# A hybrid block of attention, feed-forward layers and a state-space layer: ScalarE's order in the state-space steps

## The chip, the cores and the metric

The kernel runs on the 8 cores of one Trainium2 chip. Each core does its own share and none waits for another. The metric is device time in microseconds (us) of the slowest core, as a median over runs. PE is TensorE (matmuls), DVE is VectorE, ACT is ScalarE, POOL is GpSimd; each runs its instructions in the order of its own queue and waits on semaphores for the others.

## The reference

Sixteen sequences of 1024 rows of 256 values go through four residual layers, `x = x + f(layernorm(x))`: gated linear attention, a feed-forward, a state-space layer, and the same feed-forward again. The two that matter here, cut down:

```python
def _L0_ffn_ref(x, w_gate, w_up, w_down):          # 256 -> 704 -> 256, both layers
    gate = fp4_linear(x, w_gate)                    # x and w go to a grid of 8 magnitudes,
    y = fp4_linear(x, w_up)                         # in blocks of 16 with their own scale
    h = jax.nn.silu(gate) * y
    return fp4_linear(h, w_down)

def _selective_ssm(x, conv_w, conv_b, Win, b_in, Wout, b_out, A_log):   # N = 16
    xc = conv4(x, conv_w) + conv_b                  # 4 taps along the sequence
    proj = xc @ Win + b_in                          # delta, B (mean of pairs), C (mean of pairs)
    dA = jax.nn.softplus(delta) * -jnp.exp(A_log)
    A_bar = jnp.exp(dA)
    B_bar = B_bar_scale(A_bar, A) * B_in            # (A_bar - 1) / A, or a Taylor form
    _, h = jax.lax.associative_scan(combine, (A_bar, B_bar), axis=1)
    return C * h @ Wout + b_out
```

## The kernel before

A core holds two sequences, which are 16 tiles of 128 rows; they stay in SBUF from the first layer to the last. After the attention part, one loop runs over steps k = -3 to 40 (`step(k)` of each engine in `feed_forwards_and_state_space`), and every engine's queue is written out by hand in the order of that loop. Slots 0 to 15 are the tiles of the first feed-forward, slots 19 to 34 those of the second; slots 16 to 18 are a gap, since the second layer needs what the state-space layer adds.

A tile passes through the loop like this. ScalarE normalizes it (`f_t`), VectorE takes block maxima (`f_scale`) and reciprocals (`f_inverse`), GpSimd multiplies (`f_t`), ScalarE takes magnitudes (`f_magic`), VectorE rounds in two passes (`f_total`, `f_on_grid`) and writes two halves (`f_parts`). Two steps later TensorE transposes the halves, ScalarE copies them out (`f_xT`), TensorE multiplies by gate and up weights, ScalarE takes silu and VectorE the product h, which shares the next quantization; three steps on, TensorE transposes h in two pieces, ScalarE copies each (`f_hT` or, for every other tile, `w_magic`), TensorE multiplies by the down weights and VectorE adds to the residual. In one step the engines work on different tiles; a step in the second layer's steady stretch takes 7.13 us.

The state-space layer is threaded through the same steps. In steps 6 to 21 each tile is a head: VectorE takes its statistics (`f_s_bn`, `f_s_mv`), GpSimd turns them into a scale and a shift (`f_s_rstd`, `f_s_shift`), ScalarE normalizes (`f_s_norm`, `state_space_normalize`), TensorE transposes (`state_space_transpose`), and ScalarE copies that out (`f_s_normT`, `state_space_evict`). Every sequence is done in two halves of 512 rows, u = 0 to 3, at these steps (with `last_tile` = 4, 7, 12, 15):

| what | steps | on |
|---|---|---|
| first tap (`first_tap`, TAP_STEP) | 11, 15, 19, 23 | ScalarE |
| other taps (`fold_taps`), projection (PROJECT_STEP) | 12, 16, 20, 24 | VectorE, TensorE |
| LOG_STEP | 13, 17, 21, 25 | ScalarE |
| SOFT_STEP: decays, `soft` | 14, 18, 22, 26 | ScalarE, VectorE |
| scan (SCAN_STEP) | 15, 19, 23, 27 | VectorE |
| output of two pairs of tiles (PAIR_STEP) | 16, 17, 20, 21, 24, 25, 28, 29 | TensorE, VectorE |

Softplus is `max(delta, 0) + log(1 + exp(-|delta|))`: ScalarE takes the absolute value from PSUM (`state_space_projections`), an Exp and a Ln (`state_space_logarithms`), VectorE puts them together (`soft`), and ScalarE takes the decay by another Exp and a Square (`state_space_decays`). Exp and Ln share one table of activation functions, silu has another; ACT_TABLE_LOAD changes it. The other functions used need no change of table.

## Time and profile before

| | us |
|---|---|
| median of 3 runs | 466.63 |
| lowest, highest | 461.46, 467.81 |
| profiled execution | 461.72 |
| its span, core 7 (the slowest) | 459.8 |
| spans of the 8 cores | 449.9 to 459.8 |
| busy of core 7: PE, DVE, ACT, POOL | 359.9, 363.3, 277.1, 199.2 |

The profile page shows one execution on its slowest core. The span runs from the first to the last instruction of that core; what is outside it is 1.9 us. PEclk is the clock that the chip granted TensorE in a stretch, 1.00 being 2.4 GHz and 0.50 being 1.2 GHz. In a timeline, neighbouring instructions of an engine overlap by about 0.1 us, and the bracket behind an instruction tells how long the engine stood idle before it and what released it.

### The profile page before, as it was taken

The page shows a single profiled execution, that of the slowest core. Times are in us where ns is not written, and L with a number is a line of the kernel's source. Part 1 is how long each engine was busy: PE and PEld are TensorE (multiplying, and loading weights), DVE is VectorE, ACT ScalarE, POOL GpSimd, SP SyncE. Part 2 cuts the span into 40 slices and gives each one's busy share as a digit, 9 for nine tenths or more (in the row PEclk, how much of TensorE's full clock was granted, in tenths as well). Part 3 has the DMA queues.
Part 4 walks back from the last instruction along what each step waited for, and adds up shares of the span by engine and source line. Part 5 has one row for each costly group of instructions (what it writes and reads, how often), then busy time and mean ns, then how long its engine had stood idle before and what let it go on. Part 6 is the DMA issues. An engine that isn't in the chain of part 4 may idle for free. (4 is left out here: it accounts for less than half of the span.)

```text
span 459.8 us, 8771 instructions; the slowest of 8 cores (449.9 to 459.8 us)
## 1 busy us (share of the span) xinstructions
PE 359.9 (78%) x3089; PEld 235.6 (51%) x3089; DVE 363.3 (79%) x721; ACT 277.1 (60%) x602; POOL 199.2 (43%) x282
## 2 busy tenths in 40 slices
PE   1766787887567679999888797685687799999965
PEld 1442654646454346666545464352355566666643
DVE  1489679898769788999987978874799799999861
ACT  2312235453466768888797449757769766865531
POOL 2340426444245656776574325432136334563220
PEclk9957789999655989999989798788899999999997
DMA  6770000000000000000000000000000000000000
GB/s 112 171 210 2 0 3 1 4 1 1 2 0 0 2 1 1 2 1 1 2 1 1 0 2 0 2 0 0 2 0 8 18 23 3 25 23 24 24 24 24
DMA packets 9614, 8.31 MB, mean 18 GB/s; under 512 B 1873, under 2 KB 9314, under 8 KB 9570
## 3 DMA queue, kind: packets, MB, share of 16 engines
q1 hardware_dynamic: 9570, 7.74, 6.8%
q8 instruction: 25, 0.41, 0.4%
q14 instruction: 19, 0.16, 0.1%
HBM read 5.64 MB, written 2.10 MB: 17 GB/s over the span
## 5 line engine op out<-in xcount | busy, mean ns | idle before, releaser
L1226 PE MATMUL banks<-gateT,f_xT 128*128 128x192 f16 (+1 forms) x384 | 75.6, 348 | 31.4 <-ACT f_xT L1327 31.4
L1164 POOL TENSOR_TENSOR f_t<-f_t,f_inverse 128x960 f32<-128x960 f32 (+2 forms) x38 | 60.5, 1593 | 85.9 <-DVE f_inverse L1586 85.7
L1226 PE MATMUL banks<-upT,f_xT 128*128 128x512 f16 (+1 forms) x384 | 68.5, 319 | 0.0
L1226 PEld LDWEIGHTS banks<-gateT,f_xT 128*128 128x128 f16 x384 | 36.5, 106 | 62.4 <-ACT f_xT L1327 37.0
L1556 DVE SCALAR_TENSOR_TENSOR f_total<-f_magic,f_t 128x960 f32<-128x960 f32 (+2 forms) x38 | 39.3, 1034 | 24.9 <-ACT f_magic L1337 24.8
L1226 PEld LDWEIGHTS banks<-upT,f_xT 128*128 128x128 f16 x384 | 34.2, 101 | 17.1
L1529 DVE TENSOR_REDUCE f_scale<-f_t 128x60 f32<-128x960 f32 (+2 forms) x38 | 37.6, 990 | 4.0 <-ACT f_t L1368 1.5
L1571 DVE SCALAR_TENSOR_TENSOR f_on_grid<-f_magic,f_total 128x960 f16<-128x960 f32 (+2 forms) x38 | 37.9, 998 | 0.6
L1521 DVE SCALAR_TENSOR_TENSOR f_t<-banks,units,f_silu 128x704 f32<-128x704 f32 x32 | 28.1, 878 | 10.8 <-ACT f_silu L1356 10.7
L1327 ACT ACTIVATE f_xT<-banks 128x512 f16<-128x512 f16 x32 | 18.9, 589 | 27.0 <-PE banks L1220 27.0
L1337 ACT ACTIVATE f_magic<-f_t 128x960 f32<-128x960 f32 (+2 forms) x38 | 33.2, 873 | 3.0 <-POOL f_t L1164 2.7
L1209 PE MATMUL banks<-ident,f_parts 128*128 128x128 f16 x320 | 29.1, 223 | 7.3 <-ACT w_magic L1332 3.5
L1188 POOL TENSOR_TENSOR f_s_rstd<-f_s_mv,f_s_eps 128x1 f32<-128x1 f32 x16 | 13.1, 816 | 47.0 <-DVE f_s_mv L1562 46.9
L1356 ACT ACTIVATE f_silu<-banks,units 128x704 f32<-128x704 f32 x32 | 26.9, 842 | 7.7 <-PE banks L1226 7.6
L555 PE MATMUL banks<-qk 128*32 128x32 f32 x768 | 14.9, 211 | 16.8 <-DVE total L786 8.6
L1273 PE MATMUL banks<-downT,w_magic 128*128 128x256 f16 x176 | 25.3, 300 | 2.1 <-ACT w_magic L1345 2.1
L592 PE MATMUL banks<-normT,w_qkg 128*128 128x512 f32 x48 | 26.7, 689 | 0.0
L1209 PEld LDWEIGHTS banks<-ident,f_parts 128*128 128x128 f16 x320 | 21.2, 99 | 9.9 <-ACT w_magic L1332 4.1
L555 PEld LDWEIGHTS banks<-qk 128*32 128x32 f32 x768 | 10.6, 121 | 27.8 <-DVE total L786 14.0
L784 DVE TENSOR_TENSOR qk<-qk,total 128x256 f32<-128x256 f32 x48 | 20.0, 417 | 5.8 <-PE banks L555 4.2
L1273 PE MATMUL banks<-downT,f_hT 128*128 128x256 f16 x176 | 22.6, 279 | 2.1 <-ACT f_hT L1345 2.1
L472 POOL TENSOR_TENSOR residual<-norm,bo_all 128x1024 f32<-128x1024 f32 x4 | 9.4, 2354 | 33.5 <-DVE total L786 24.9
(191 smaller groups left out, 870.5 us busy)
## 6 DMA issues: line engine op xcount, KB each, us to landing
x_res<-L_attn_a_x SPq DMA_DIRECT2D x4, 512.0 KB, 10.5
out<-x_res SPq DMA_DIRECT2D x8, 256.0 KB, 2.2
w_rows<-L_ffn_w_down SPq DMA_DIRECT2D x1, 704.0 KB, 13.0
w_rows<-L_ffn_w_gate SPq DMA_DIRECT2D x1, 640.0 KB, 10.7
w_rows<-L_ffn_w_up SPq DMA_DIRECT2D x1, 640.0 KB, 11.5
w_qkg<-L_attn_a_Wq SPq DMA_DIRECT2D x1, 128.0 KB, 4.1
w_qkg<-L_attn_a_Wk SPq DMA_DIRECT2D x1, 128.0 KB, 4.6
w_qkg<-L_attn_a_Wg SPq DMA_DIRECT2D x1, 128.0 KB, 4.8
```

Source lines behind the costliest of these rows:

```text
L555: last = nc.tensor.matmul(small_ps[b * BASE:(b + 1) * BASE, (i * T + c) * BASE:(i * T + c + 1) * BASE], kn[:, t0:t0 + BASE], qn[:, t0:t0 + ...
L592: last = nc.tensor.matmul(proj_ps[:, bank, :], w_qkg[:, which, c], normT[:, c], start=c == 0, stop=c == DC - 1)
L1164: nc.gpsimd.tensor_tensor(t, t, broadcast(inverse[:, blocks].unsqueeze(2), [P, count, QBLOCK]), ALU.mult).then_inc(t_ready, 1)
L1209: last = nc.tensor.transpose(hT_ps[:, c - first], sides[:, o, at:at + P], ident16[:])
L1226: last = nc.tensor.matmul(out[:, first:end], xT[:, n % 2, c], w[:, side, wc, first:end], start=j == 0, stop=j == len(passes) - 1)
L1273: last = nc.tensor.matmul(y_ps, part, w, start=j == 0, stop=j == len(passes) - 1)
L1337: nc.scalar.activation(magic[:, cols], t_all[:, 1 - p, cols], ACT.Abs, scale=MAGIC).then_inc(magic_ready, 1)
L1356: nc.scalar.activation(silu[:, p], gate_ps, ACT.Silu, scale=units[:, 0:1]).then_inc(silu_ready, 1)
L1521: nc.vector.scalar_tensor_tensor(t[:, 0:inter], up_ps, units[:, 1:2], silu[:, r], ALU.mult, ALU.mult).then_inc(h_ready, 1)
L1529: nc.vector.tensor_reduce(scale[:, p, s], by_block(t[:, cols]), AX_X, ALU.max, apply_absolute_value=True).then_inc(peaks, 1)
L1556: nc.vector.scalar_tensor_tensor(total[:, past], magic[:, past], MAGIC, before[:, past], ALU.max, ALU.add).then_inc(summed, 1)
L1571: nc.vector.scalar_tensor_tensor(on_grid[:, past], magic[:, past], MAGIC, total[:, past], ALU.max, ALU.subtract).then_inc(rounded, 1)
```

## The change

No instruction is added or dropped; the order changes on three engines. On ScalarE:

- Exp and Ln of softplus go from the end of step LOG_STEP to the next step, behind `f_magic`. Their table is loaded at the end of LOG_STEP, behind everything else of that step.
- `f_s_norm` of a head goes from the end of its step to the next step, behind `f_magic` (and behind Exp and Ln there).
- The decays go from just ahead of silu to ahead of the copy `f_s_normT`; silu's table is loaded right behind them.
- `f_high` goes from the end of the step to right behind silu, and the first tap from the end of the step to right behind `f_high`.

On TensorE the transposes of a head go behind the last piece of gate and the first piece of up (`gate_done`). On VectorE `soft` goes from between the residual add and `f_scale` to behind `f_total`.

ScalarE, from the end of step 13 (LOG_STEP) into step 14 (SOFT_STEP). `w_rows` is the buffer of the 16x512 state-space values; L1421 and L1423 are Exp and Ln, L1433 and L1434 the decays. Before:

```order
L1368 ACTIVATE f_t<-x_res,f_shift,f_rstd 128x256
L1419 ACT_TABLE_LOAD
L1421 ACTIVATE w_rows<-w_rows 16x512
L1423 ACTIVATE w_rows<-w_rows 16x512
L1377 ACTIVATE f_high<-f_scale 128x120
L1382 ACTIVATE f_root<-f_squares,units 128x1
L1403 ACTIVATE f_s_norm<-x_res,f_s_shift,f_s_rstd 128x256
L1327 ACTIVATE f_xT<-banks 128x512
```

The same stretch now (L1419 and L1421 are now Exp and Ln, L1431 and L1432 the decays):

```order
L1462 ACT_TABLE_LOAD
L1325 ACTIVATE f_xT<-banks 128x512
L1330 ACTIVATE w_magic<-banks 128x1024
L1335 ACTIVATE f_magic<-f_t 128x960
L1419 ACTIVATE w_rows<-w_rows 16x512
L1421 ACTIVATE w_rows<-w_rows 16x512
L1403 ACTIVATE f_s_norm<-x_res,f_s_shift,f_s_rstd 128x256
L1431 ACTIVATE w_rows<-w_rows,f_decay_bias,f_a_neg 16x512
L1432 ACTIVATE w_rows<-w_rows,f_square_bias,f_square_scale 16x512
L1433 ACT_TABLE_LOAD
L1453 ACTIVATE f_s_normT<-banks 128x2x128
L1346 ACTIVATE w_magic<-banks 128x384
```

Exp, Ln and the head's norm no longer stand ahead of `f_xT`; they and the decays with silu's table now stand ahead of `f_s_normT` and of the second copy of h, behind which silu comes.

ScalarE, end of step 15 (TAP_STEP), now; before, `f_s_norm` stood between `f_high` and the taps (L1444, x2):

```order
L1356 ACTIVATE f_silu<-banks,units 128x704
L1361 ACTIVATE f_high<-f_scale 128x120
L1443 ACTIVATE f_s_conv<-f_s_normT,s_conv_b,s_tap 128x511 x2
L1325 ACTIVATE f_xT<-banks 128x512
```

The taps no longer stand behind a head's norm, which comes after `f_xT` now.

```diff
--- before.py
+++ after.py
@@ TensorE, feed_forward
                 wait_some(pe, h_ready, through(x - 1))
-                state_space_transpose(k)
                 project(x, gateT, gate_ps, BANK, inter)
                 project(x, upT, up_ps, 0, edge).then_inc(gate_done, 1)
-            else:
-                state_space_transpose(k)
+            state_space_transpose(k)
@@ ScalarE, feed_forward
+            state_space_logarithms(k)
+            state_space_normalize(k - 1)
             state_space_projections(k)
+            state_space_decays(k)
             state_space_evict(k)
...
-            state_space_decays(k)
             n = k - 2
             if live(n):
...
                 nc.scalar.activation(silu[:, p], gate_ps, ACT.Silu, scale=units[:, 0:1]).then_inc(silu_ready, 1)
+            if slot_live(k):
+                act.wait_ge(scale_ready, slots_through(k))
...
+                nc.scalar.activation(high[:, p, s], broadcast(scale[:, p, s].unsqueeze(2), [P, s.stop - s.start, 2]),
+                                     ACT.Identity).then_inc(high_ready, 1)
+            first_tap(k)
...
-            state_space_logarithms(k)
             if k + 3 >= tiles:
                 row_sums(k + 3)
-            if slot_live(k):
...
         def state_space_logarithms(k):
-            if k in LOG_STEP:
-                u = LOG_STEP.index(k)
-
-                nc.scalar.preload_act_table_set("natural_log_exp_and_others")
+            if k in SOFT_STEP:
+                u = SOFT_STEP.index(k)
                 act.wait_ge(evacuated, u + 1)
@@ ScalarE, state_space_decays
                 nc.scalar.activation(taylor, soft, ACT.Square, scale=square_scale[:], bias=square_bias[:]).then_inc(taylor_ready, 1)
+                nc.scalar.preload_act_table_set("silu_and_others")
@@ ScalarE, step
             feed_forward(k)
-            state_space_normalize(k)
-            first_tap(k)
+            if k in LOG_STEP:
+                nc.scalar.preload_act_table_set("natural_log_exp_and_others")
@@ VectorE, feed_forward
-            if k in SOFT_STEP:
...
             if now:
...
                                                ALU.max, ALU.add).then_inc(summed, 1)
+            if k in SOFT_STEP:
+                u = SOFT_STEP.index(k)
+                dve.wait_ge(log_ready, u + 1)
...
+                nc.vector.scalar_tensor_tensor(soft, s_ps[DELTA], b_neg[:], soft, ALU.max, ALU.add).then_inc(soft_ready, 1)
```

## Rows read from the trace of the kernel before

**Rows 1.** Stretches of the span, core 7: busy us of each engine, then granted clock (PEclk).

```profile
258.00:272.40 14.40, 12.52 (x69) 7.26 (x67) 13.53 (x24) 6.83 (x13) 5.40 (x7) 0.76 0.01 2
...
381.70:388.80 7.10, 6.86 (x61) 4.61 (x59) 6.33 (x11) 5.48 (x13) 2.54 (x5) 1.00 0.02 3
```

**Rows 2.** The chain that ended last, in order of time: start, us, engine, tile.

```profile
389.00 0.61 ACT f_xT L1327
...
396.12 0.61 ACT f_xT L1327
```

**Rows 3.** Timeline of ScalarE, steps 11 and 12: start us, us, instruction, [idle before <- releaser].

```profile
212.91 1.01 ACT L1337 ACTIVATE f_magic<-f_t 128x960 f32<-128x960 f32 x1
...
215.17 0.49 ACT L1345 ACTIVATE f_hT<-banks 128x384 f16<-128x384 f16 x1 [0.50 <-PE banks L1212]
...
218.30 1.50 ACT L1444 ACTIVATE f_s_conv<-f_s_normT,s_conv_b,s_tap 128x512 f32<-128x512 f32 x2
219.71 0.57 ACT L1327 ACTIVATE f_xT<-banks 128x512 f16<-128x512 f16 x1
```

**Rows 4.** Timeline of TensorE, step 11.

```profile
213.69 0.66 PE L1226 MATMUL banks<-gateT,f_xT 128*128 128x192 f16 x6
```

**Rows 5.** Timeline of ScalarE, steps 12 to 15.

```profile
228.59 0.60 ACT L1403 ACTIVATE f_s_norm<-x_res,f_s_shift,f_s_rstd 128x256 f32<-128x256 f32 x1 [1.62 <-POOL f_s_shift L1192]
...
235.05 1.28 ACT L1419 ACT_TABLE_LOAD   x1
...
237.00 0.63 ACT L1423 ACTIVATE w_rows<-w_rows 16x512 f32<-16x512 f32 x1
...
238.41 0.57 ACT L1327 ACTIVATE f_xT<-banks 128x512 f16<-128x512 f16 x1
...
243.49 0.49 ACT L1345 ACTIVATE w_magic<-banks 128x384 f16<-128x384 f16 x1 [0.90 <-PE banks L1212]
243.87 0.80 ACT L1433 ACTIVATE w_rows<-w_rows,f_decay_bias,f_a_neg 16x512 f32<-16x512 f32 x1
...
246.69 0.85 ACT L1356 ACTIVATE f_silu<-banks,units 128x704 f32<-128x704 f32 x1
...
248.61 0.58 ACT L1327 ACTIVATE f_xT<-banks 128x512 f16<-128x512 f16 x1
```

**Rows 6.** Timeline of VectorE, step 15.

```profile
254.00 1.13 DVE L1556 SCALAR_TENSOR_TENSOR f_total<-f_magic,f_t 128x960 f32<-128x960 f32 x1
```

**Rows 7.** Timeline of ScalarE, around the start of step 16.

```profile
257.82 0.60 ACT L1403 ACTIVATE f_s_norm<-x_res,f_s_shift,f_s_rstd 128x256 f32<-128x256 f32 x1 [4.15 <-POOL f_s_shift L1192]
...
259.73 0.58 ACT L1327 ACTIVATE f_xT<-banks 128x512 f16<-128x512 f16 x1
```

**Rows 8.** Timeline of TensorE, steps 16 and 18.

```profile
257.64 0.40 PE L1220 MATMUL banks<-ident,f_parts 128*128 128x128 f16 x4 [1.01 <-DVE f_parts L1580]
...
260.36 2.74 PE L1226 MATMUL banks<-gateT,f_xT 128*128 128x512 f16 x6 [1.88 <-ACT f_xT L1327]
...
284.15 2.53 PE L1273 MATMUL banks<-downT,w_magic 128*128 128x256 f16 x11 [0.74 <-ACT w_magic L1345]
```

**Rows 9.** Timeline of ScalarE, steps 17 and 18.

```profile
272.57 0.60 ACT L1327 ACTIVATE f_xT<-banks 128x512 f16<-128x512 f16 x1 [4.28 <-PE banks L1220]
...
276.71 0.84 ACT L1356 ACTIVATE f_silu<-banks,units 128x704 f32<-128x704 f32 x1
```

**Rows 10.** Timeline of ScalarE, steps 21 to 23.

```profile
311.11 0.85 ACT L1356 ACTIVATE f_silu<-banks,units 128x704 f32<-128x704 f32 x1
...
316.64 0.57 ACT L1327 ACTIVATE f_xT<-banks 128x512 f16<-128x512 f16 x1
...
326.16 0.58 ACT L1327 ACTIVATE f_xT<-banks 128x512 f16<-128x512 f16 x1
```

**Rows 11.** Timeline of ScalarE, steps 26 and 28.

```profile
362.57 0.85 ACT L1356 ACTIVATE f_silu<-banks,units 128x704 f32<-128x704 f32 x1
...
373.69 0.60 ACT L1327 ACTIVATE f_xT<-banks 128x512 f16<-128x512 f16 x1 [1.47 <-PE banks L1220]
```

More of the change, by code:

```diff
@@ L1356, in feed_forward @@
                 nc.scalar.activation(silu[:, p], gate_ps, ACT.Silu, scale=units[:, 0:1]).then_inc(silu_ready, 1)
+            if slot_live(k):
+                act.wait_ge(scale_ready, slots_through(k))
+                wait_some(act, parts_ready, slots_through(k - 2))
+                s = slot_blocks(k)
+                nc.scalar.activation(high[:, p, s], broadcast(scale[:, p, s].unsqueeze(2), [P, s.stop - s.start, 2]),
+                                     ACT.Identity).then_inc(high_ready, 1)
+            first_tap(k)
             n = k + 2
@@ L1369, in feed_forward @@
                                      scale=rstd[:, 1 - p:2 - p]).then_inc(norm_ready, 1)
-            state_space_logarithms(k)
             if k + 3 >= tiles:
                 row_sums(k + 3)
-            if slot_live(k):
-                act.wait_ge(scale_ready, slots_through(k))
-                wait_some(act, parts_ready, slots_through(k - 2))
-                s = slot_blocks(k)
-                nc.scalar.activation(high[:, p, s], broadcast(scale[:, p, s].unsqueeze(2), [P, s.stop - s.start, 2]),
-                                     ACT.Identity).then_inc(high_ready, 1)
             n = k + 2
@@ L1535, in feed_forward @@
                                                ALU.mult, ALU.add).then_inc(y_added, 1)
-            if k in SOFT_STEP:
-                u = SOFT_STEP.index(k)
-                dve.wait_ge(log_ready, u + 1)
-                if u == 0:
-                    dve.wait_ge(s_bias_step, BIAS_STEPS)
-                nc.vector.scalar_tensor_tensor(soft, s_ps[DELTA], b_neg[:], soft, ALU.max, ALU.add).then_inc(soft_ready, 1)
             if now:
@@ L1557, in feed_forward @@
                                                ALU.max, ALU.add).then_inc(summed, 1)
+            if k in SOFT_STEP:
+                u = SOFT_STEP.index(k)
+                dve.wait_ge(log_ready, u + 1)
+                if u == 0:
+                    dve.wait_ge(s_bias_step, BIAS_STEPS)
+                nc.vector.scalar_tensor_tensor(soft, s_ps[DELTA], b_neg[:], soft, ALU.max, ALU.add).then_inc(soft_ready, 1)
             if i is not None:
```

## The prediction, made before the changed kernel was timed

> **What bounds the kernel now.** I read the chain that ended last first. In the second layer's steady stretch, where no state-space work is left, it runs through TensorE and the copy `f_xT`, and one step follows the other after 7.13 us [rows 2]; there TensorE is busy for 6.86 of 7.10 us at the full clock [rows 1]. I therefore take the start of `f_xT` as the beat of a step. Then I read ScalarE's timeline for the steps with state-space work and noted where this beat is late. From step 12 (219.71) to step 28 (373.69) [rows 3, 11] sixteen steps take 154.0 us, where sixteen steady ones would take 114.1. These 40 us are what an order can win at most. In some of these steps VectorE is the bound (13.53 busy of 14.40 us in step 16), in some ScalarE stands in front of `f_xT`, and TensorE, left idle, is then granted less clock (0.76 on average in step 16 [rows 1]). I go through the steps and carry one number, the **lead**: how much earlier than in the trace before a step begins.
>
> **The steady head steps (6 to 11): nothing.** A head's norm leaves the end of the step and goes behind `f_magic`. ScalarE idled there anyway, 0.50 us ahead of the second copy of h [rows 3]. TensorE now transposes the head behind two more pieces of 6 matmuls. The first of them started at 213.69, right behind the transposes (0.22 us), and each moves the next by 0.5 us (0.66 less the overlap) [rows 4], so the transposes come at 213.47 + 1.0 = 214.47. The norm is ready at 212.91 + 0.91 + 0.60 = 214.42. It just fits. The copies behind it come about 0.4 us later, and silu with them, but TensorE needs the copy only at 216.4. Zero, with an upper bound of 0.3 us a step for the loss; that is a rival below. In step 11 the 0.5 us of the norm leaves the queue ahead of the taps (1.50 [rows 3]) and 0.4 comes back through the later silu, so step 12 starts at 219.6 instead of 219.71.
>
> **Step 12 to 14: the logarithm leaves the end of the step.** In front of `f_xT` of step 13 the norm waited 1.62 us for GpSimd's shift [rows 5]. It waits no longer there, but TensorE's transposes are ready only at 228.8, so this is worth 0.2 (between 0 and 1.6; I take the transposes, which don't move). In step 13, Exp and Ln (0.66 each, from load to load end 236.33 and Ln at 237.00 [rows 5]) and the norm (0.5) leave the stretch between silu and the next `f_xT`: 1.8. The table load stays in it. TensorE waits about 0.4 for the norm, which stands behind a late `f_magic`, so silu is 0.3 later. Lead at step 14: 1.8 - 0.3 = 1.5, so it starts at 236.95 instead of 238.41.
>
> The Trainium skill, "ScalarE: Activation LUTs", section "What ACT_TABLE_LOAD costs", says that every switch to another set costs the load of about 1.28 us and a drain of about 1.38 us. The load agrees with the row; the drain does not show here, since between the load's end at 236.33 and Ln at 237.00 there is room for Exp alone. By the page, step 14's chain below would be 1.4 us longer and my sum smaller by it in each of four such steps.
>
> **Step 14: the new chain.** From `f_xT` ScalarE now goes: to the end of `f_magic` 2.4 us, Exp and Ln 1.3, then `soft` on VectorE (0.73, with the handing over 0.85, the norm beside it), two decays 1.45 (0.80 each, overlapping by 0.1 [rows 5]), silu's table 1.3 (1.28), the head's copy 0.35. That is 7.6 us to the second copy of h, which stood 5.08 behind `f_xT` (238.41 to 243.49 [rows 5]). So it starts at 244.6 instead of 243.49: TensorE's down matmuls wait for it, about 1.8 us idle, and begin 0.4 later than before (245.05). Silu, though, follows at once, at 245.0 instead of 246.69 [rows 5]: the table load and the decays are past. The down matmuls take about 2.0 (seventeen; eleven of them take 2.53 at half clock [rows 8], so half of 2.53 x 17/11). Next `f_xT`: 245.05 + 2.0 + 0.45 (the next transposes) = 247.5 instead of 248.61. Lead at step 15: 1.1 for TensorE, 1.7 for VectorE, which waited for silu.
>
> **Step 15 to 17: the large gain.** Step 15 is VectorE's (scan, 3.5 us): `f_total` at 254.00 [rows 6] comes 1.8 earlier, and with it the parts and TensorE's transposes, 255.85 instead of 257.64 [rows 8]. `f_xT` follows 0.4 later, at 256.25. Before, it came only at 259.73: ScalarE idled 4.15 us for the shift of the head, and the taps stood behind that [rows 7]. Now the taps stand behind `f_high` and are long done, and the norm comes after `f_xT`. Lead at step 16: 3.5. In step 16, TensorE's gate matmuls took 2.74 us after 1.88 idle [rows 8], twice the full-clock time, as did those behind them; the average of 0.76 over 14.40 us [rows 1] is (1 - 0.76) x 14.4 = 3.5 us of lost time. Now its wait is 0.1 to 0.4, and I take the clock as full. Then VectorE's folds (4.06) bound the step, 2.0 later than TensorE alone would. Lead at step 17: 5.4 (267.2 instead of 272.57 [rows 9]).
>
> **Step 17 to 18: given back.** Silu 17 starts at 271.4 instead of 276.71 [rows 9]. Step 18 has no tile for `f_xT` and no silu. Before, the decays stood behind the second copy of h there and no table was loaded for silu at all, so the down matmuls started 7.4 us after silu 17 (284.15 [rows 8]). Now the same chain of 7.2 us as in step 14 stands in front of that copy: 274.85 + 7.2 = 282.1. Lead: 2.0. It stays at 2.0 through steps 19 and 20, which lose 1.0 (the norm ahead of the copy) and win it back (taps 0.9 to 3 earlier).
>
> **Step 21 to 23.** Silu's table is there already in step 21 (its load went to step 18), so silu starts at 308.6 instead of 311.11 [rows 10]: 2.5. Exp, Ln and the norm leave the step's end: lead 4.1 at step 22 (316.64). Step 22's chain wins another 0.9, since Exp and Ln fill a wait for TensorE and nothing needs a second copy of h: 5.0 at step 23 (326.16).
>
> **Step 23 to 28.** Steps 23, 24 and 25 are VectorE's, and carry 5.0. Step 25's end wins 1.3. Step 26 is like step 14: silu at 356.0 instead of 362.57 [rows 11], but the down matmuls wait 3.7 us for the copy and, as I take it, then run at half clock (2.53 for eleven of them [rows 8]). Lead at step 28: 5.1, 368.6 instead of 373.69. From step 29 on TensorE is the bound, and the lead stays.
>
> **The sum.** 1.5 - 0.4 + 2.4 + 1.9 - 3.4 + 2.1 + 0.9 + 0.1 = 5.1. The profiled execution took 461.7: that gives **456.6**. The median of the three runs lay 4.9 higher, at 466.6, by what differs from run to run; less 5.1 it is 461.5. I predict **461**, a gain of 1.1%.
>
> **What is uncertain.** The clock after TensorE's new waits of 1.8 us (step 14) and 3.7 us (step 26). If it falls in both, the lead is 3.7; if in neither, 6.5; I took one of each. Below that lies what is new in the trace.
>
> **The rivals.**
>
> *The head's transposes become late (no change).* TensorE waits for `f_norm` in the plain steps too. The margin of 0.05 us speaks for it, the idle 0.5 us of ScalarE against it. Sixteen heads at 0.3 us are 4.8: 461.4 profiled, 466 as a median. Chance 0.14.
>
> *The chain in front of h's second copy becomes the bound (slower).* I priced it at 3.4 us in step 18 and let most of it be covered in the other three. If it costs 3.4 in steps 14, 22 and 26 as well, and TensorE then runs its down matmuls at half clock (1.9 each for the three), that is 10.2 + 5.7 less the 1.8 us already counted, 14.1 against the gain of 5.1: 9 us slower, 475.6 as a median. It decides from the point where TensorE's idle time ahead of the copy is over about 4 us in each of the four steps. Against it: in step 14 silu comes earlier all the same, and VectorE, not TensorE, bounds the step behind. Chance 0.06.
>
> *TensorE keeps the full clock (over 2%).* Granted clock under 1 costs (1 - clock) x length, 3.5 us in step 16 alone [rows 1]. If steps 18 to 26 lose their idle time as well, 4 to 5 us come on top: 447 to 452 profiled, 456 as a median. For it: the idle gaps shrink in steps 21 to 23. Against it: new waits stand in steps 14, 18 and 26. Chance 0.14.
>
> *A table load holds ScalarE up for longer than its own time.* If it cost as much again as it lasts (1.28 us [rows 5]) where it now stands, ahead of the copy of h or the head in four steps, up to 5.1 us go and nothing is gained: 466.6. For it nothing in the rows: Exp, 0.63 us long, fits between the load's end and Ln. Chance 0.02. The page "ScalarE: Activation LUTs" of the Trainium skill, in the section named above, has such a cost in its drain.
>
> The forecast has the other 0.64.
>
> **Numbers.** Forecast's own range: 3.7 to 6.5 of gain, and up to 4.9 between profiled and median, 455 to 463. The asked range takes in part of the full-clock case below and no change above: **453 to 467.5**. Over 2% is what a measurement of this kernel can tell from no change. Faster by that 0.14, within 0.81, slower 0.05.
>
> **What would show it.** Right: 1.8 us less from silu of step 13 to the next `f_xT`; no wait for `f_s_shift` ahead of `f_xT` or the taps; granted clock near 1 in step 16; TensorE idle 1.8 to 4 us for the second copy of h in steps 14, 18 and 26; silu of step 21 without a table load. Wrong: TensorE waiting for `f_s_norm` in steps 7 to 12, or the clock at half level in steps 14 to 16. The weakest term is the 5.4 at step 17, which stands on the clock.

## The result, and the profile after

The changed kernel took 465.64 us as a median of 20 runs (461.79 to 482.61), the kernel before 466.17 in 20 runs beside it (458.94 to 489.52). The ratio of the comparable runs is 1.0061, with a 95% interval of 1.0034 to 1.0087: 0.6% slower, and within 2% the same. Every ratio here leaves out runs in which the cores of one half of the chip were slower at a lower clock, or which were well above the fastest, so it need not be the ratio of the medians. On another chip the same kernel gave 1.0023 (0.998 to 1.0065). I had predicted 461, a gain of 1.1%.

From the page of the changed kernel, its slowest core (5) in an execution of 465.44 us. The third line is the granted clock in 40 equal slices.

```profile
span 463.7 us, 8759 instructions; the slowest of 8 cores (455.1 to 463.7 us)
...
PE 373.1 (80%) x3089; PEld 242.7 (52%) x3089; DVE 363.4 (78%) x721; ACT 277.2 (60%) x602; POOL 198.4 (43%) x282
...
PEclk9966878887555788999999997667989899999987
```

VectorE, ScalarE and GpSimd were busy for what they were before (363.3, 277.1, 199.2); TensorE for 13 us more, with the same instructions. So some of them ran at a lower clock. The stretches say where. For both kernels: from to, length, busy time of PE, PEld, DVE, ACT, POOL, then the granted clock. The bounds are the starts of `f_xT` in steps 10, 17, 21 and 28. Before, core 7:

```profile
0.00:140.00 140.00, 93.67 (x1177) 64.33 (x1177) 100.12 (x285) 57.52 (x124) 52.44 (x65) 0.85 0.18 42
...
204.17:272.57 68.40, 59.60 (x433) 38.35 (x431) 61.77 (x100) 48.47 (x96) 38.26 (x52) 0.93 0.01 1
272.57:306.95 34.38, 26.05 (x164) 15.87 (x161) 26.40 (x55) 25.59 (x62) 14.85 (x32) 0.80 0.00 1
306.95:373.69 66.74, 50.09 (x336) 30.94 (x337) 51.81 (x79) 48.70 (x106) 21.09 (x33) 0.92 0.02 5
```

After, core 5 (step 28 starts at 376.64; the last row stops 1.44 short of it):

```profile
0.00:140.00 140.00, 102.70 (x1177) 70.12 (x1177) 98.42 (x272) 55.47 (x114) 51.32 (x60) 0.75 0.19 42
...
207.05:271.11 64.06, 56.82 (x433) 36.09 (x431) 59.35 (x96) 48.17 (x96) 35.19 (x51) 1.00 0.01 2
271.11:312.37 41.26, 29.34 (x164) 17.84 (x161) 28.58 (x60) 26.86 (x62) 16.39 (x34) 0.71 0.00 1
312.37:375.20 62.83, 49.57 (x325) 30.43 (x325) 50.68 (x77) 48.21 (x105) 21.12 (x33) 0.89 0.02 5
```

Three things are to be seen. Steps 10 to 17 became 4.34 us shorter, at full clock, as predicted in kind. **Steps 17 to 21**, which hold the gap between the two feed-forward layers (steps 18 to 20), became **6.88 us longer**, and TensorE ran there at 0.71 instead of 0.80. Steps 21 to 28 take 64.27 us (312.37 to 376.64) instead of 66.74. From step 10 to step 28 it takes 169.59 instead of 169.52: nothing is left of the gain.

The rest of the 3.8 us between the two spans is 2.5 us in the attention part and the start of the loop, which the edit does not touch (first `f_xT` at 147.2 instead of 144.7), 0.4 in steps 2 to 10 and 0.85 behind step 36. In that attention part the clock was 0.75 instead of 0.85. Six of the eight cores have so low a clock (0.72 to 0.75 there, 0.847 to 0.855 over the whole span), two have not. One of the six and one of the two:

```profile
core 5: 463.7 us, clock 0.853
core 6: 455.1 us, clock 0.903
```

The step table below is used for all experiments. It gives the time in us between the starts of `f_xT` of two steps, on most cores of the profiled execution; a second value is that of other cores, and "to" gives a range.

| | 12-14 | 14-15 | 15-16 | 16-17 | 17-21 | 21-22 | 22-23 | 23-25 | 25-28 | 7-29 |
|---|---|---|---|---|---|---|---|---|---|---|
| before | 18.7 | 8.8 / 10.2 | 11.1 | 11.9 / 12.8 | 33.7 / 34.4 | 9.7 | 9.4 | 19.2 | 28.1 | 196.3 / 199.7 |
| changed | 18.1 | 10.5 | 8.7 | 11.2 | 40.4 to 41.3 | 7.6 | 8.6 | 20.2 | 27.8 | 199.1 to 200.0 |
| n1, norm back | 18.1 | 12.0 / 10.5 | 8.4 / 9.0 | 10.9 / 11.9 | 37.3 / 39.3 | 7.7 | 8.6 | 20.2 / 19.3 | 27.8 | 196.6 / 197.7 |
| n2, decays back | 18.1 | 9.5 | 10.0 | 11.2 | 37.8 / 38.6 to 39.3 | 9.0 | 11.2 | 19.3 | 27.5 | 199.5 / 202 |
| n3, norm back in the gap | 18.1 | 10.5 | 8.7 | 11.2 | 37.4 | 7.6 | 8.6 | 20.1 | 27.8 | 196 |
| n4, and decays, taps later | 17.5 | 10.5 | 8.7 | 11.2 | 32.7 / 33.8 | 9.0 | 8.6 | 20.2 / 21.2 | 27.4 | 191.6 / 194.1 |
| n5, and silu's table early | 17.5 | 10.5 | 8.7 | 11.2 | 34.8 to 35.5 | 7.6 | 8.6 | 19.3 | 27.6 to 28.0 | 192 |
| n6, changed with filler | 18.1 | 10.5 | 8.7 | 11.2 | 35.2 / 33.6 | 7.6 | 8.6 | 19.3 / 20.2 | 28.0 / 27.8 | 193.0 / 192.4 |
| n7, logarithms alone | 17.8 | 9.1 | 11.1 | 11.9 | 33.6 / 34.1 | 8.5 | 9.0 | 20.0 | 26.2 | 193.3 |
| o1, n5 with filler | 17.5 | 10.5 | 8.7 | 11.2 | 32.0 / 34.5 | 7.6 | 8.6 | 20.2 | 27.8 | 189.9 / 192.8 |
| o2, before with filler | 18.7 | 8.8 / 10.2 | 11.1 | 10.3 to 12.9 | 33.8 / 32.3 | 9.7 | 9.5 | 19.2 | 29.5 / 28.1 to 28.5 | 196.3 / 200.4 |

Single cores lie outside (17-21 takes 39.0 on core 1 of the changed kernel). Behind step 29 all of them take 49.89 us to step 36, and mostly 28.0 to 28.3 from there to the end; n2 and n4 have up to 29.2, and no core is outside 27.4 to 30.1. "Before" has two values in several columns: the same instructions in the same order, on cores that were granted another clock. Core 7, from which [rows 1 to 11] come, has the longer value in 14-15, 16-17 and 17-21, as cores 4 and 6 have.

### The profile page after: what moved, and what is told of

Its sections match the earlier page's. It is cut to its first block and busy times, and to the rows that moved or that the text cites. A ratio compares the mean times of both kernels' runs of the same rounds, so it can differ in the third digit from the quotient of the medians.

```text
span 463.7 us, 8759 instructions; the slowest of 8 cores (455.1 to 463.7 us)
## 1 busy us (share of the span) xinstructions
PE 373.1 (80%) x3089; PEld 242.7 (52%) x3089; DVE 363.4 (78%) x721; ACT 277.2 (60%) x602; POOL 198.4 (43%) x282
## 5 line engine op out<-in xcount | busy, mean ns | idle before, releaser
L1226 PE MATMUL banks<-gateT,f_xT 128*128 128x192 f16 (+1 forms) x384 | 68.5, 332 | 17.4 <-ACT f_xT L1325 17.4
L1226 PE MATMUL banks<-upT,f_xT 128*128 128x512 f16 (+1 forms) x384 | 70.6, 324 | 0.0
L1226 PEld LDWEIGHTS banks<-gateT,f_xT 128*128 128x128 f16 x384 | 34.9, 102 | 49.0 <-ACT f_xT L1325 22.8
L1549 DVE SCALAR_TENSOR_TENSOR f_total<-f_magic,f_t 128x960 f32<-128x960 f32 (+2 forms) x38 | 39.3, 1034 | 21.7 <-ACT f_magic L1335 21.6
L1570 DVE SCALAR_TENSOR_TENSOR f_on_grid<-f_magic,f_total 128x960 f16<-128x960 f32 (+2 forms) x38 | 37.8, 995 | 0.6
L1520 DVE SCALAR_TENSOR_TENSOR f_t<-banks,units,f_silu 128x704 f32<-128x704 f32 x32 | 28.1, 879 | 9.7 <-ACT f_silu L1356 9.6
L1271 PE MATMUL banks<-downT,w_magic 128*128 128x256 f16 x176 | 26.5, 309 | 9.0 <-ACT w_magic L1346 9.0
L592 PE MATMUL banks<-normT,w_qkg 128*128 128x512 f32 x48 | 30.5, 777 | 0.0
L1271 PEld LDWEIGHTS banks<-downT,w_magic 128*128 128x128 f16 x176 | 18.8, 109 | 16.6 <-ACT w_magic L1346 10.5
L1271 PE MATMUL banks<-downT,f_hT 128*128 128x256 f16 x176 | 24.3, 292 | 1.8 <-ACT f_hT L1346 1.8
L1209 PEld LDWEIGHTS banks<-ident,f_parts 128*128 128x128 f16 x320 | 22.4, 102 | 5.8 <-ACT f_hT L1330 2.6
L784 DVE TENSOR_TENSOR qk<-qk,total 128x256 f32<-128x256 f32 x48 | 20.1, 419 | 6.9 <-PE banks L555 5.2
L1533 DVE SCALAR_TENSOR_TENSOR x_res<-banks,units,x_res 128x256 f32<-128x256 f32 x32 | 15.2, 474 | 13.0 <-PE banks L1271 13.0
## 6 DMA issues: line engine op xcount, KB each, us to landing
w_rows<-L_ffn_w_gate SPq DMA_DIRECT2D x1, 640.0 KB, 11.2
w_rows<-L_ffn_w_up SPq DMA_DIRECT2D x1, 640.0 KB, 11.1
```

The costliest lines, as they stand in the source:

```text
L592: last = nc.tensor.matmul(proj_ps[:, bank, :], w_qkg[:, which, c], normT[:, c], start=c == 0, stop=c == DC - 1)
L1209: last = nc.tensor.transpose(hT_ps[:, c - first], sides[:, o, at:at + P], ident16[:])
L1226: last = nc.tensor.matmul(out[:, first:end], xT[:, n % 2, c], w[:, side, wc, first:end], start=j == 0, stop=j == len(passes) - 1)
L1271: last = nc.tensor.matmul(y_ps, part, w, start=j == 0, stop=j == len(passes) - 1)
L1520: nc.vector.scalar_tensor_tensor(t[:, 0:inter], up_ps, units[:, 1:2], silu[:, r], ALU.mult, ALU.mult).then_inc(h_ready, 1)
L1549: nc.vector.scalar_tensor_tensor(total[:, past], magic[:, past], MAGIC, before[:, past], ALU.max, ALU.add).then_inc(summed, 1)
```

## Where the gap's time went

TensorE in steps 18 to 20, first the kernel before: start us, us, instruction, [idle before <- releaser]. The eight transposes of h start a step, the down matmuls end its chain.

```profile
281.93 0.44 PE L1297 MATMUL banks<-ident_sb,f_s_norm 128*128 128x128 f32 x2 [1.83 <-ACT f_s_norm L1403]
...
288.00 1.04 PE L1209 MATMUL banks<-ident,f_parts 128*128 128x128 f16 x8
...
291.49 1.38 PE L1273 MATMUL banks<-downT,f_hT 128*128 128x256 f16 x11 [0.87 <-ACT f_hT L1345]
...
293.55 1.13 PE L1286 MATMUL banks<-s_w_out,f_gated 17*128 17x256 f32 x4
295.30 0.62 PE L1209 MATMUL banks<-ident,f_parts 128*128 128x128 f16 x8 [0.62 <-DVE f_parts L1580]
...
299.81 2.53 PE L1273 MATMUL banks<-downT,w_magic 128*128 128x256 f16 x11 [0.59 <-ACT w_magic L1345]
```

The changed kernel:

```profile
282.11 0.65 PE L1295 MATMUL banks<-ident_sb,f_s_norm 128*128 128x128 f32 x2 [3.46 <-ACT f_s_norm L1403]
...
286.02 2.53 PE L1271 MATMUL banks<-downT,w_magic 128*128 128x256 f16 x11 [2.81 <-ACT w_magic L1346]
...
289.53 0.62 PE L1209 MATMUL banks<-ident,f_parts 128*128 128x128 f16 x8
292.44 0.69 PE L1295 MATMUL banks<-ident_sb,f_s_norm 128*128 128x128 f32 x2 [2.28 <-ACT f_s_norm L1403]
...
294.18 2.53 PE L1271 MATMUL banks<-downT,f_hT 128*128 128x256 f16 x11 [0.59 <-ACT f_hT L1346]
...
298.02 2.07 PE L1284 MATMUL banks<-s_w_out,f_gated 17*128 17x256 f32 x4
300.02 1.03 PE L1209 MATMUL banks<-ident,f_parts 128*128 128x128 f16 x8
...
302.97 0.69 PE L1295 MATMUL banks<-ident_sb,f_s_norm 128*128 128x128 f32 x2 [1.91 <-ACT f_s_norm L1403]
...
304.71 2.53 PE L1271 MATMUL banks<-downT,w_magic 128*128 128x256 f16 x11 [0.59 <-ACT w_magic L1346]
```

In the gap TensorE has no gate and up matmuls to do. The head's norm now stands on ScalarE behind the first copy of h and `f_magic`, and TensorE waits for it (3.46, 2.28, 1.91 us) ahead of h's last transposes. It waited there before too, but for less (1.83 in step 18, nothing in step 19, 0.35 in step 20). From `f_xT` of step 17 to the down matmuls of step 18 the changed kernel takes 14.91 us, before 11.58: 3.33 more, where I had said 3.4. From there to `f_xT` of step 21 it takes 26.35 instead of 22.80, **3.55 more, where I had said none on balance**. That divides as follows: down 18 to the transposes of step 19, 3.51 (before 3.85); to down 19, 4.65 (3.49), the wait for the norm; to the transposes of step 20, 5.84 (3.81), half clock, with down at 2.53 instead of 1.38 and the output of a pair (`s_w_out`) at 2.07 instead of 1.13; to down 20, 4.69 (4.51); to `f_xT`, 7.66 (7.14). Seen the other way: of the 6.88 us of the whole gap, 3.29 are the same 164 matmuls taking longer (29.34 us busy instead of 26.05), and the other 3.6 are idle time of TensorE.

## The experiments

**Theory W (waits):** the new places of norm and decays in the gap cost what TensorE waits for them. **Theory K (clock):** those waits matter mostly since TensorE, idle before each short group, is granted half its clock for the group. **Theory O:** the low clock in the attention part is of the chip and the run, not of the change.

**n1: the norm back everywhere.** In `feed_forward` of ScalarE `state_space_normalize(k - 1)` goes, and stands again at the end of the step; TensorE's transposes stand again ahead of gate's last piece.

```diff
-            state_space_normalize(k - 1)
             state_space_projections(k)
...
             feed_forward(k)
+            state_space_normalize(k)
             if k in LOG_STEP:
```

> The changed kernel with one part undone: a head's norm stands at the end of its step again and TensorE transposes it behind the first piece of gate, as before. In the changed kernel the stretch from f_xT of step 17 to that of step 21 takes 39.0 to 41.3 us, where it took 33.7 to 34.4 before. Theory W (in steps 18 to 20, which have no tile for gate and up, TensorE has nothing to do while it waits for the norm behind f_magic, 3.5, 2.3 and 1.9 us): the stretch shrinks to 36 us or less, since only the chain of the decays stays in step 18; but step 15 to 16 grows from 8.7 to 11.1 us again, as the norm waits for GpSimd's shift ahead of the next f_xT. Rival C (the stretch is long because the chip grants TensorE half the clock there for another reason): it stays at 40. Time against the kernel before: W 0.99 to 1.00, C 1.00 to 1.01.

Ratio 0.9984 (0.993 to 1.0038), 462.86. 17-21 falls to 37.3 on six cores (39.3 on two), not to the 36 expected, so the norm's new place costs 3 to 4 us in the gap. I had expected step 15 to grow to 11.1 again, since GpSimd's shift came late there before [rows 7]; it took 8.4. The norm still waits 1.33 us for the shift there, right ahead of `f_xT`, but the taps stand ahead of it now and not behind. In exchange step 14 grew to 12.0 on six cores.

**n2: the decays back everywhere**, ahead of silu, and no load of silu's table behind them.

```diff
-            state_space_decays(k)
             state_space_evict(k)
...
+            state_space_decays(k)
             n = k - 2
             if live(n):
...
-                nc.scalar.preload_act_table_set("silu_and_others")
```

> The changed kernel with one part undone: the decays stand behind the second copy of h, just ahead of silu, as before, and silu's table is loaded when silu comes. Theory D (the chain of 6.8 us in front of the second copy of h is the larger part of the loss in step 18): from step 17 to 21 the stretch shrinks by 3 us or more, to 37; in steps 14 and 26 TensorE's down matmuls no longer wait and the stretches 14 to 15 (10.5 us) and 26 to 27 (11.8 us) come out at 10.5 or less and 10 or less. Theory W (the norm is the larger part): 17 to 21 shrinks by less than 2 us. Time against the kernel before: D 0.99 to 1.00, W 1.00 to 1.005.

Ratio 1.0129 (1.0064 to 1.0194) from three comparable runs, 467.09: slower, where I had expected faster. The step times do not bear out that much. Five cores take 199.5 us from step 7 to 29, as the changed kernel does, and the other three 202; why those three differ is open. The gap gains 3 (37.8), but 21-22 loses 1.4 (silu's table is loaded in front of silu again) and 22-23 loses 2.6, and in 14 to 16 the gain of 1.0 is lost again by 1.2. So the decays' new place earns 2.6 us in step 22 and 0.2 in steps 14 and 15, and costs 3 in step 18; in steps 26 and 27 it makes little difference (19.7 instead of 20.0).

**n3: the norm back in steps 18 to 20 only.**

```diff
-            state_space_normalize(k - 1)
+            if k not in GAP_STEPS:
+                state_space_normalize(k - 1)
...
             feed_forward(k)
+            if k + 1 in GAP_STEPS:
+                state_space_normalize(k)
```

> The changed kernel with the norm put back to the end of the step for the three heads that TensorE transposes in steps 18, 19 and 20 alone. Theory W: from step 17 to 21 the stretch shrinks from 40.4 to 36 or less, with nothing changed elsewhere, so the time is 0.99 to 0.995 of the kernel before. Rival C: 40 us still, and no change in time. Theory D: the stretch shrinks by 2 us at most, as the decays' chain covers the wait of step 18.

Ratio 0.9948 (0.9904 to 0.9991), 458.63. The gap takes 37.4, again not the 36 expected. Its waits for the norm are gone but for 0.35, and the down matmuls of step 18, which stand behind the decays, now wait for 5.80 us. They start 15.3 us behind `f_xT` of step 17 instead of 14.9, so all that the norm gives back comes in steps 19 and 20.

**n4: n3, with the decays back in step 18 too (silu's table is then loaded at silu, in step 21), and the first tap behind the next tile's `f_t`.**

```diff
-            state_space_decays(k)
+            if k not in GAP_STEPS:
+                state_space_decays(k)
...
+            if k in GAP_STEPS:
+                state_space_decays(k)
             n = k - 2
...
-            first_tap(k)
             n = k + 2
...
+            first_tap(k)
             if k + 3 >= tiles:
                 row_sums(k + 3)
...
-                nc.scalar.preload_act_table_set("silu_and_others")
+                if k not in GAP_STEPS:
+                    nc.scalar.preload_act_table_set("silu_and_others")
```

> The changed kernel with three edits: the norm back to the end of the step for the heads of steps 18 to 20; the decays of step 18 behind the second copy of h, with silu's table loaded at silu; and the first tap behind f_t of the next tile instead of ahead of it. My theory: 17 to 21 takes 34 us or less (before: 33.7 to 34.4), and in steps 12, 20 and 24 VectorE no longer waits 0.8 us for f_t ahead of the block maxima, so 12 to 13 takes 9.2 instead of 9.9 us and 24 to 25 10.4 instead of 10.8. Together 7 to 8 us less than the changed kernel, 0.985 of the kernel before. Rival: what these steps win is taken by the next wait or by TensorE's clock, and under half of it arrives, 0.995.

Ratio 0.9868 (0.9797 to 0.994) from two comparable runs. Both places can be read in its step times. The gap takes 32.7 on five cores and 33.8 on three, 7 to 8 us less than in the changed kernel, and the down matmuls of step 18 start 11.6 us behind `f_xT` of step 17, as before the change. And 12-14 takes 17.46 instead of 18.13. One expectation missed: step 24 was to fall from 10.8 to 10.4 and rose to 11.7 or 12.2. VectorE's block maxima in step 12 of the changed kernel, then of this one (same columns):

```profile
222.47 1.15 DVE L1528 TENSOR_REDUCE f_scale<-f_t 128x60 f32<-128x960 f32 x1 [0.77 <-ACT f_t L1375]
```

```profile
217.32 1.15 DVE L1536 TENSOR_REDUCE f_scale<-f_t 128x60 f32<-128x960 f32 x1
```

With the tap's two instructions (1.53) ahead of `f_t`, VectorE, which bounds step 12, stands idle for 0.77; without, for nothing.

**n5: n4, but silu's table loaded right behind step 18's decays** (n4 without its last edit).

> The kernel of the last experiment (norm of the gap's heads back, decays of step 18 behind the second copy of h, first tap behind f_t) with silu's table loaded right behind the decays of step 18 as well, where ScalarE has time, instead of at silu in step 21. My theory: step 21 to 22 takes 7.6 us instead of 9.0, all else stays: 1.4 us less than that kernel, 0.983 of the kernel before. Rival: the load delays f_t of the next tile in step 18, for which VectorE waits, and nothing is won.

Ratio 0.9901 (0.9849 to 0.9954), 457.3. 21-22 falls from 9.0 to 7.57, as expected, but the gap grows from 32.7 to 34.8 or more. The load stands ahead of `f_t` and of the head's norm at the end of step 18, for which TensorE waits again (0.45 to 1.34 us by the core), and more of its work behind that is at half clock (granted 0.71 to 0.80 in the gap, against 0.80 to 0.84 in n4). On core 0:

```profile
278.25 0.44 PE L1296 MATMUL banks<-ident_sb,f_s_norm 128*128 128x128 f32 x2 [1.34 <-ACT f_s_norm L1408]
...
284.32 2.07 PE L1285 MATMUL banks<-s_w_out,f_gated 17*128 17x256 f32 x4
```

(In n4 the first has no idle time and the second takes 1.1 to 1.3.) The steps as a whole are no shorter than in n4.

**n6: the changed kernel with filling work.** TensorE gets 12, 4 and 4 more matmuls (128x512) in steps 18, 19 and 20, into a bank of gate that nobody reads then. They do work whose result is dropped, and no order is changed.

```diff
             if live(h):
...
                 transpose_h(h, 0, HT_FIRST)
+            if tiles + 2 <= k < tiles + GAP + 2:
+                fill(k, 6 if k == tiles + 2 else 4)
...
                 transpose_h(h, HT_FIRST, HC)
+            if k == tiles + 2:
+                fill(k, 6)
```

> The changed kernel with matmuls added that nobody reads (into gate's bank, which is free between steps 17 and 21): 6 ahead of the head's transposes and 6 ahead of the down matmuls in step 18, 4 ahead of the head's transposes in steps 19 and 20. TensorE does more work but idles less. Theory K (of the 6.5 us that steps 17 to 21 lost, the part beyond the waits themselves is TensorE at half clock in steps 18 to 20: down matmuls 4.1 us instead of 2.3 three times, the pair 2.1 instead of 1.1): the granted clock stays near 1 there and the stretch shrinks from 40.4 us by 2 to 4, though work was added. Rival: the clock does not matter, since ScalarE and VectorE set these steps; the stretch stays or grows.

Ratio 0.9900 (0.9862 to 0.9938), 456.31: twenty useless matmuls make the kernel 1.2% faster than without them on the same chip (n8 below). The gap on core 0, as a stretch, and two of its groups:

```profile
261.50:295.06 33.56, 25.71 (x184) 15.60 (x181) 28.45 (x60) 26.83 (x62) 16.85 (x34) 1.00 0.00 1
```

```profile
276.40 1.38 PE L1281 MATMUL banks<-downT,w_magic 128*128 128x256 f16 x11 [1.78 <-ACT w_magic L1356]
...
282.68 1.38 PE L1281 MATMUL banks<-downT,f_hT 128*128 128x256 f16 x11 [0.59 <-ACT f_hT L1356]
```

TensorE still waits for norm and decays, yet the clock is 1.00, TensorE is busy for 3.6 us less with twenty matmuls more, and the stretch is 7.7 us shorter than on core 5 of the changed kernel. Cores 6 and 7 agree; the other five were granted 0.90 to 0.95 and take 35.1 to 35.2. I had expected 2 to 4 us; it is 5 to 8. None of it comes from step 18: its down matmuls start 14.90 us behind `f_xT` of step 17 with the filling and without. Behind them the gap takes 18.7 or 20.3 us instead of 26.35. Since only work was added and no order was changed, theory K holds for what lies behind step 18. For the 3.3 us of step 18 itself theory W holds: the filling leaves them, and the decays' old place removes them (n4). The Trainium skill, "TensorE: Matmul & The Clock Gate", section "HAM oscillation — how this bites in real kernels", describes a like pattern: groups of matmuls parted by waits begin at the half clock each time, and the loss is the time at that clock times a half. By its formula the gap loses, as an estimate, (1 - 0.71) x 41.26 = 12.0 us in the changed kernel and (1 - 0.80) x 34.38 = 6.9 in the kernel before. The trace agrees as far as the direction goes: of the 12.0 at most 7.7 came back in n6.

**n7: the kernel before with the logarithms' part alone.** Exp and Ln in the next step behind `f_magic`, `soft` behind `f_total`, the table at the end of LOG_STEP; norm, decays, taps and `f_high` as before.

```diff
+            state_space_logarithms(k)
             state_space_projections(k)
...
-            state_space_logarithms(k)
             if k + 3 >= tiles:
```

> The kernel before with one part of the change alone: Exp and Ln behind the next f_magic, their table at the end of LOG_STEP, soft behind f_total; norm, decays, taps and TensorE's order stay. By my prediction's working 1.3 us leave the end of step 13, but Exp and Ln then stand ahead of the second copy of h, which in step 18 costs 1.3. From step 12 to 14 it takes 17.5 to 18.1 us (before 18.7), 17 to 21 takes 34 to 35 (33.7 to 34.4 before), 21 to 22 8.4 (9.7). Theory S (the parts are nearly independent): 7 to 29 is 2 to 4 us shorter than before, 0.993. Rival: the logarithm's move is what makes step 18 slow, 17 to 21 takes 37 or more, and the time is 1.00 or above.

Ratio 0.9939 (0.9889 to 0.999), 456.44 against 461.43. It takes 193.3 from step 7 to 29, 3 us less than the better cores of before and 6 to 6.7 less than the changed kernel. One part of the change alone brings in the median the 5 us that the whole was expected to bring; by the ratio of the comparable runs it is 0.6%, 2.8 us.

**n8: the changed kernel again, on another chip.**

> The changed kernel once more, on the same chip as the others. Of its profile, two thirds of the cores ran the attention part, up to the f_xT of step 2, in 143 to 148 us at a mean clock near 0.85; before, all took 140.5 to 144.7 at 0.90 to 0.92, though no instruction of that part was moved. Theory O (that has nothing to do with the change): here most cores show 0.89 to 0.91 and 140 to 145 us, and the ratio to the kernel before is 1.000 to 1.004, what 7 to 29 gives by itself (199.3 to 199.8 us against 195.5 to 199.8). Rival: the changed kernel has the lower clock again in most cores, where the kernel before on the same chip has not, and the ratio is 1.006 or more.

Ratio 1.0023 (0.998 to 1.0065), 463.13. The step table is the same to 0.1 us, but for the 41.3 of the gap, which six cores have here. Counting every core of every comparable run, the mean clock was under 0.88 in 4 of 56 here, against 84 of 112 for the same kernel on the first chip, and in 12 of 144 for the kernel before on this chip. The core clocks of the kernel before on the first chip are known for one execution alone, but its median there was 466.17, against 461.43 here, so it was slower there too. That speaks for theory O: the 2.5 us of the attention part are most likely none of the change's.

**o1: n5 with n6's filling**, and **o2: the kernel before with n6's filling.** The edits are those shown for n4 to n6.

> The kernel with norm and decays put back in steps 18 to 20, the first tap behind the next tile's projection, silu's table loaded behind step 18's decays (n5), and the 6+6, 4 and 4 matmuls of n6 into gate's unread banks. Theory K (the half clock of steps 18 to 20 is the main price, whatever lowered it): granted clock 0.95 or more there, f_xT of step 17 to that of step 21 takes 32 to 33.5 us instead of 34.8 to 35.5, 21 to 22 stays 7.57, steps 7 to 29 take 189 to 190.5 us, ratio to before 0.983 to 0.99. Rival (waits bound these steps once the magnitudes come early; ScalarE's order is the bound): the clock is 1.00 too, but 17 to 21 stays at 34 to 35.5 and the ratio at 0.99 or above, as in n5 and n6.

> The kernel before with the same filling matmuls alone. Theory K: in before, steps 18 to 20 run at a clock of about 0.80 (step 19 at full clock), so at full clock throughout 17 to 21 falls from 33.7-34.4 to 31.5 to 33 and the ratio is 0.993 to 0.998. Rival (the fillers' gain in n6 came from something of the changed kernel alone, as before's TensorE already waits for ScalarE in steps 18 and 20): 17 to 21 stays 33.5 or more, ratio 0.998 to 1.002. If it falls as far as in n6 (6 us or more), what the two kernels share, and not the half clock behind the late norm, would be the larger part.

o1: ratio 0.983 (0.9771 to 0.9889), 451.96 against 461.39 beside it. o2: 0.9983 (0.9951 to 1.0015), 459.83. The gap on core 0 of o1, then of o2:

```profile
264.15:296.12 31.97, 27.23 (x184) 16.34 (x181) 28.23 (x60) 26.57 (x62) 17.10 (x32) 0.95 0.00 1
```

```profile
263.30:295.61 32.31, 27.11 (x184) 16.21 (x181) 27.13 (x56) 25.43 (x62) 14.56 (x30) 0.95 0.00 1
```

o1 takes 31.97 on seven cores, as theory K said (34.5 at 0.85 on the eighth). It is 9.4 us faster in the median than the kernel before, 6.5 to 9.9 of them between steps 7 and 29. Whether that is more than 2% is not settled by five runs. o2 came out between its theories. With a clock of 0.90 to 0.95 on all cores the gap falls to 32.3 on three of them, 1.4 us less than the better cores of before, but takes 33.7 to 33.8 on the other five, which is what the rival had named, as is the ratio; and 25-28 grew by 1.2 to 1.5 on five cores. A higher clock is worth little to the old order. With the filling in both, the gap takes 33.6 (three cores) or 35.1 to 35.2 (five) in the changed order, and 32.3 (three) or 33.7 to 33.8 (five) in the old one: **the order itself costs 1.3 to 1.4 us there; the other 5.5 of the 6.9 us, by difference, go with the clock that it brings about.** The 1.3 is a balance: the down matmuls of step 18 start 2.9 us later (14.90 against 11.97), and what stands behind them takes 1.5 to 1.7 less. No run raised the clock by other means than the filling, so the 5.5 rests on this pair.

## Why the prediction was wrong

Offsets are against core 7 of before, counted from step 10; the numbers of after are core 5's.

| lead at step | 14 | 15 | 16 | 17 | 21 | 22 | 23 | 25 | 28 |
|---|---|---|---|---|---|---|---|---|---|
| predicted | 1.5 | 1.1 | 3.5 | 5.4 | 2.0 | 4.1 | 5.0 | 5.0 | 5.1 |
| measured | 0.6 | 0.3 | 2.7 | 4.3 | -2.5 | -0.4 | 0.5 | -0.6 | -0.1 |

The time of 465.64 lies outside the forecast's own range (455 to 463) and inside the wider one that was to take in no change. It is also the 466 of the first rival, but by luck: that rival's cause did not happen, as the next lines show.

**Steps 7 to 10.** Priced at zero. They take 22.20 instead of 22.04, 0.05 a step (0.15 on two cores), within the bound that I gave; the rival of 0.3 a step did not happen.

**Steps 12 to 14, the first miss (0.9).** From silu of step 13 to the next `f_xT` 3.51 us pass instead of 5.20, 1.7 less where I had said 1.8. But I had not looked at what stands behind the tap at its new place: the next tile's `f_t`, and VectorE behind that. It costs 0.7 (n4), and comes on top of a gain of 0.2 that did not show.

**Step 14** went as worked out, and TensorE kept the full clock (1.00) behind its wait of 1.79 us for the second copy. ScalarE, after:

```profile
240.65 0.60 ACT L1325 ACTIVATE f_xT<-banks 128x512 f16<-128x512 f16 x1
...
242.94 0.61 ACT L1419 ACTIVATE w_rows<-w_rows 16x512 f32<-16x512 f32 x1
...
245.03 0.82 ACT L1431 ACTIVATE w_rows<-w_rows,f_decay_bias,f_a_neg 16x512 f32<-16x512 f32 x1 [0.31 <-DVE w_rows L1556]
245.75 0.80 ACT L1432 ACTIVATE w_rows<-w_rows,f_square_bias,f_square_scale 16x512 f32<-16x512 f32 x1
246.57 1.28 ACT L1433 ACT_TABLE_LOAD   x1
247.86 0.39 ACT L1453 ACTIVATE f_s_normT<-banks 128x256 f32<-128x256 f32 x1
248.14 0.49 ACT L1346 ACTIVATE w_magic<-banks 128x384 f16<-128x384 f16 x1
248.51 0.85 ACT L1356 ACTIVATE f_silu<-banks,units 128x704 f32<-128x704 f32 x1
...
251.18 0.60 ACT L1325 ACTIVATE f_xT<-banks 128x512 f16<-128x512 f16 x1 [1.13 <-PE banks L1220]
```

The chain from `f_xT` to the second copy of h is 7.49 us (said: 7.6), the step 10.53 (10.55). The load follows the Square at once (246.55) and the next instruction follows the load at once (247.85), so the drain of about 1.38 us that the Trainium skill, "ScalarE: Activation LUTs", section "What ACT_TABLE_LOAD costs", adds to a load does not show on either side of it.

**Steps 15 to 17** take 8.72 and 11.21, where 8.75 and 10.95 had been worked out. The wait of 4.15 for the shift [rows 7] is gone and the clock is 1.00 from step 10 to 17, both as said. In step 15 ScalarE now waits for TensorE alone:

```profile
256.20 1.52 ACT L1443 ACTIVATE f_s_conv<-f_s_normT,s_conv_b,s_tap 128x511 f32<-128x511 f32 x2
259.90 0.60 ACT L1325 ACTIVATE f_xT<-banks 128x512 f16<-128x512 f16 x1 [2.18 <-PE banks L1220]
```

But the gain was measured against one core. Steps 14 to 17 take 34.2 on core 7 of before, 31.8 on core 0 and 30.1 on core 1, with the same instructions; the changed kernel takes 30.5 on all. The 3.7 us of gain on core 7 are 1.4 on core 0 and a loss on core 1. The prediction took the clock of its one core (0.76 in step 16 [rows 1]) for a property of the kernel; on core 0 it is 0.86 in the same step, on core 1 it is 1.00.

**Steps 17 to 21, the step that failed (3.5).** The chain in step 18 cost 3.33 (said: 3.4). What failed is the sentence that steps 19 and 20 lose 1.0 and win it back. They lose 3.55. I counted the norm as ScalarE's 0.5 us ahead of the copy of h, not as a wait that stands on TensorE ahead of h's last transposes, and I let the clock there be what it was. Step 19 ran mostly at full clock before, with gaps of 0.7 and 0.9 us in front of its groups; with a gap of 2.28 it ran at half. n3 gives 3 to 4 us back for the norm, n4 some 4 more for the decays, and n6 shows that in steps 19 and 20 the waits can stay if the clock does.

**Steps 21 to 23** gain 2.11 and 0.88 (said: 2.1 and 0.9), with silu's table in place and Exp and Ln in an idle stretch. **Steps 23 and 24** lost 1.07, where I had carried the lead: step 23 takes 9.48 instead of 8.72 and is VectorE's (9.15 busy). The traces show why. The 0.88 won in step 22 was the lead of `f_xT` alone: VectorE's block maxima of that step start 9.03 us behind `f_xT` of step 22 now, and 8.94 before.

```profile
325.58 1.15 DVE L1529 TENSOR_REDUCE f_scale<-f_t 128x60 f32<-128x960 f32 x1
```

```profile
327.94 0.95 DVE L1520 SCALAR_TENSOR_TENSOR f_t<-banks,units,f_silu 128x704 f32<-128x704 f32 x1 [3.55 <-ACT f_silu L1356]
328.98 1.15 DVE L1528 TENSOR_REDUCE f_scale<-f_t 128x60 f32<-128x960 f32 x1
```

(Before, then after.) From there to `f_xT` of step 24 it takes 9.30 before and 9.09 now, so step 23, which VectorE sets, gives back most of what step 22 had won. **Steps 25 to 28** gained 0.55 (27.79 from 28.34), where 0.1 had been said. In step 26 TensorE waited 3.02 us for the second copy (said: 3.7), and the clock fell there as I had taken it: eleven down matmuls took 2.53.

The sum of the misses from step 10 on is 0.9 + 0.2 + 3.5 + 1.1 - 0.5 = 5.2, which is the whole predicted gain. The forecast's own range counted a lost clock in steps 14 and 26 only, and its slower rival put the price on the same chain in three more steps, not on the norm in the gap. All the signs that I had named for being right came true. The wait for `f_s_norm` that I had named as a sign against came in step 14 (1.00 us) and in steps 18 to 20, where I had not looked for it, and not in steps 7 to 12.

## What to carry to other kernels

Moving work into another engine's idle time is free only where nobody waits behind it: ask of each place in the loop separately, above all where a pipeline is thinly filled, and use one order in the full steps and another there. A new wait on a thinly loaded TensorE can cost more through the granted clock than by itself: from the transposes of step 19 to those of step 20, the wait for the norm added 1.2 us and the slower matmuls behind it 2.0. Compare the granted clock of the stretch before and after, and try work of no use as a test. Before a gain is worked out from a low clock on the slowest core, look whether the other cores of the same execution have it.

## What the runs showed of the hardware

The same instructions of one kernel took one of two or three fixed lengths for a step, by the core: 8.76 or 10.22 us in step 14 of before, 9.22 or 10.70 in step 26, while steps 15 (11.12) and 21 (9.69) agree to 0.02 us on all eight. The longer ones go with a lower granted clock, 0.83 and 0.84 instead of 1.00. Less waiting did not always mean more clock: o1, which waits less for the norm in the gap than n6, has nowhere more than 0.95 there, and on core 0 one group of down matmuls at 2.53 us (step 19), while three cores of n6 have 1.00, and 1.38 for that group. Twenty matmuls that nobody reads, 5 us of work at full clock, made the changed kernel 7 us shorter (463.13 to 456.31 in the median). And up to the first `f_xT` the same kernel had a mean granted clock of 0.74 on core 5, which took 147.2 us, and 0.85 on core 6 of the other chip, which took 145.1; but core 2 beside the former took 143.4 at 0.75, so the mean clock alone does not set that length.
